# A new order of work between cross attention and feed forward, and weighings of the values in adjacent pairs

**Profiler page.** One profiled execution on the slowest core, in us unless ns is written; L12 is line 12 of the kernel. 1 busy time (PEld: TensorE's weight loads), 2 busy tenths in 40 slices (PEclk: granted clock), 3 DMA queues, 4 the chain that ended last, 5 costly groups with the idle time before them and its releaser, 6 DMA issues.

```text
span 1538.4 us, 25741 instructions
## 1 busy us (share of the span) xinstructions
PE 1502.7 (98%) x9310; PEld 1241.5 (81%) x9310; DVE 842.6 (55%) x1799; ACT 575.5 (37%) x1100; POOL 518.9 (34%) x368
## 2 busy tenths in 40 slices
PE   6999999999999999999999999999999989999998
PEld 5888888888888888888888778888887667887886
DVE  5643343334443334533344677666666898676767
ACT  4331212112211122111221266666666666444443
POOL 2441203004004003021040265444445767364543
PEclk9999999999999999999999999999999999999999
DMA  5110100101001001001000100000000000000001
GB/s 171 56 55 1 56 1 1 56 0 55 2 2 56 0 1 55 1 2 62 1 1 0 42 10 10 9 9 7 7 6 12 10 13 1 1 1 28 27 1 55
DMA packets 35326, 33.99 MB, mean 22 GB/s; under 512 B 12163, under 2 KB 27538, under 8 KB 35222
## 3 DMA queue, kind: packets, MB, share of 16 engines
q1 hardware_dynamic: 35222, 32.60, 6.6%
HBM read 27.87 MB, written 4.19 MB: 21 GB/s over the span
## 4 chain that ended last, share of the span: by engine, by line
PE 93%; DVE 4%; issue 1%; DMA 1%; ACT 1%; POOL 0%; SPq 0%; DVEq 0%; ACTq 0%
PE c_ps_g L2244 10%; PE a_kv_ps L50 8%; PE a_kv_ps L52 8%; PE a_kv_ps L51 8%; PE c_ps_y L2260 7%; PE b_ps_x L822 6%; PE a_q_ps L50 4%; PE a_q_ps L52 4%; PE a_q_ps L51 4%; PE a_last_ps L50 4%; PE a_last_ps L52 4%; PE a_last_ps L51 4%; PE a_kvm_ps L408 4%; PE a_num_ps L417 4%; PE b_ps_s L879 3%; PE b_ps_t L918 2%
## 5 line engine op out<-in xcount | busy, mean ns | idle before, releaser
L540 DVE COPY a_kv_diag<-a_kvm_ps 64x130 f32<-64x130 f32 x256 | 74.3, 290 | 451.8 <-PE a_kvm_ps L408 450.0
L2337 DVE SCALAR_TENSOR_TENSOR c_acc<-c_ps_g,c_gu_s,c_acc 128x512 f32<-128x512 f32 x264 | 192.3, 749 | 68.5 <-ACT c_acc L2311 34.9
L314 ACT ACTIVATE a_k_rows<-a_kv_ps 128x256 f32<-128x256 f32 x128 | 49.1, 384 | 398.3 <-PE a_kv_ps L52 398.3
L277 POOL TENSOR_TENSOR a_odd<-raw,ones 128x1024 fp32r<-128x1024 f32 (+1 forms) x12 | 29.2, 2464 | 270.4 <-PE a_last_ps L52 270.4
L563 DVE TENSOR_TENSOR x<-x,a_last_ps 128x512 f32<-128x512 f32 x128 | 88.0, 688 | 32.1 <-PE a_last_ps L52 31.7
L329 ACT ACTIVATE a_q_cols<-a_q_ps 128x512 f32<-128x512 f32 x64 | 38.2, 598 | 177.6 <-PE a_q_ps L52 177.6
L50 PE MATMUL a_kv_ps<-even,a_h_colsh 128*128 128x512 f32 x256 | 102.8, 402 | 0.0
L2244 PE MATMUL c_ps_g<-even,c_w_gu 128*128 128x512 f32 x288 | 94.3, 411 | 7.7 <-DVE c_acc L2337 2.9
L52 PE MATMUL a_kv_ps<-even,a_h_colsl 128*128 128x512 f32 x256 | 100.9, 394 | 0.0
L51 PE MATMUL a_kv_ps<-even,a_h_colsh 128*128 128x512 f32 x256 | 100.7, 394 | 0.0
L50 PE MATMUL a_kv_ps<-a_odd,a_h_colsh 128*128 128x512 f32 x256 | 100.2, 391 | 0.0
(11 more groups left out here) (400 smaller groups left out, 3981.9 us busy)
## 6 DMA issues: line engine op xcount, KB each, us to landing
raw<-in_L_attn_Wk SPq DMA_DIRECT2D x8, 512.0 KB, 4.8
raw<-in_L_attn_Wv SPq DMA_DIRECT2D x8, 512.0 KB, 6.4
raw<-in_L_attn_Wq SPq DMA_DIRECT2D x8, 512.0 KB, 3.7
raw<-in_L_attn_Wo SPq DMA_DIRECT2D x8, 512.0 KB, 7.3
x<-in_x SPq DMA_DIRECT2D x3, 1024.0 KB, 11.1
out_x<-x SPq DMA_DIRECT2D x3, 1024.0 KB, 4.2
normed<-in_ctx SPq DMA_DIRECT2D x16, 128.0 KB, 2.1
raw<-in_L_xattn_Wq SPq DMA_DIRECT2D x1, 1024.0 KB, 5.3
```

Source lines behind the costliest of these rows:

```text
L540: ins = dve.tensor_copy(kv_diag[p][at, :, AUG * e:AUG * (e + 1)], kvm_ps[at, 0:PAIRS * 2 * AUG].rearrange("p (j e) -> p j e", j=PAIRS) [:, ...
L2337: dve.scalar_tensor_tensor(acc, self.psum("group", n, q), self.gu_s[:, a, n % self.C, k:k + 1], acc, ALU.mult, ALU.add).then_inc(self.summ ...
```

**Timings so far.**

| what | value |
| --- | --- |
| time, median of 3 runs | 1542.62 us (1539.21 to 1543.46) |
| profiled execution, time and span | 1540.38 us, 1538.4 us |
| TensorE (PE) busy | 1502.7 us, 98% |
| VectorE (DVE) busy | 842.6 us, 55% |
| ScalarE (ACT) busy | 575.5 us, 37% |
| GpSimd (POOL) busy | 518.9 us, 34% |
| mean granted TensorE clock | 0.996 |
| busy of PE, DVE, ACT, POOL in 1060 to 1100 us | 40.00, 26.85, 24.62, 18.28 us, clock 1.00 |
| the same in 1240 to 1250 us | 6.14, 9.59, 4.16, 5.67 us, clock 0.83 |

**Computes.**

```python
x = x + linear_attention(layernorm(x))            # 32 heads of 64
# cross attention: 32 heads of 16, context 16 x 128 x 256, rotary positions on q and k
q = rope(layernorm(x) @ Wq); k, v = split(ctx @ Wkv); k = rope(k)
w = softmax(einsum('bqhd,bkhd->bhqk', q, k) / 4)
x = x + einsum('bhqk,bkhd->bqhd', w, v).reshape(b, n, 512) @ Wout + bout
# feed forward: weights packed as 4-bit floats, eight to a word, a scale for each 128 inputs
w_gu, w_down = dequant_fp4(gate_up_packed, gate_up_scales), dequant_fp4(down_packed, down_scales)
gate, up = split(layernorm(x) @ w_gu.T)           # 2 x 1408
y = (silu(gate) * up) @ w_down.T
x = x + y / sqrt(mean(y * y) + 1e-6)
```

**Change tried.** In the steady steps the weighing of set 0 moves from the end of one step to the next, so that sets 0 and 1 are weighed one right after the other, and set 2 moves down beside set 3. In the seam TensorE's, ScalarE's and VectorE's lists are reordered. The first four batches are normalised for the feed forward by ScalarE instead of GpSimd, the table of Silu is loaded at a set place, the scaling of a down chunk on GpSimd is one instruction instead of four, VectorE's decodings of chunks stand one place earlier (chunk 5 in the tail instead of in step 2), and the variances of batches 4 to 11 move out of the stretch between steps 2 and 3.

```diff
@@ -970,6 +970,8 @@
             self.logits(pe, s, p, 3)
         if finish:
             self.logits_t(pe, n, o, 2)
+            if not second:
+                self.weigh_values(pe, n, o, 0)
             self.weigh_values(pe, n, o, 1)
         if second:
             pe.wait_ge(self.q_cols_done, done(4 * s + 3))
@@ -992,8 +994,6 @@
             self.logits_t(pe, n, o, 3)
         if turn:
             self.logits(pe, m, o, 0)
-        if finish:
-            self.weigh_values(pe, n, o, 2)
         if attend:
             self.turn_max(pe, s, turn)
         if project:
@@ -1012,7 +1012,8 @@
         if attend:
             self.logits_t(pe, s, p, 0)
         if finish:
-            self.weigh_values(pe, n, o, 3)
+            for c in range(2, 4):
+                self.weigh_values(pe, n, o, c)
         if turn:
             self.turn_q(pe, m, o, 2)
             self.project_v(pe, m, o, 0, project)
@@ -1028,8 +1029,6 @@
             self.logits_t(pe, s, p, 1)
         if turn:
             self.logits(pe, m, o, 2)
-        if attend:
-            self.weigh_values(pe, s, p, 0)
         if turn:
             self.turn_q(pe, m, o, 3)
         if second:
@@ -1653,7 +1652,8 @@
         a, z = b - 1, b - 2
         self.logits(pe, a, 0, 3)
         self.logits_t(pe, z, 1, 2)
-        self.weigh_values(pe, z, 1, 1)
+        for c in range(2):
+            self.weigh_values(pe, z, 1, c)
         self.turn_last_q(pe, 0)
         self.turn_last_k(pe, 0)
         ffn.turn_scales(pe)
@@ -1662,11 +1662,11 @@
         self.logits(pe, b, 1, 0)
         self.weigh_values(pe, z, 1, 2)
         self.turn_max(pe, a, True)
+        ffn.turn_x(pe, 0)
         self.turn_last_q(pe, 1)
         self.turn_last_k(pe, 1)
-        ffn.turn_x(pe, 0)
+        self.weigh_values(pe, z, 1, 3)
         self.logits(pe, b, 1, 1)
-        self.weigh_values(pe, z, 1, 3)
         self.turn_last_q(pe, 2)
         pe.wait_ge(ffn.ln.lo_done, 1)
         self.project_v(pe, b, 1, 0, False)
@@ -1691,15 +1691,15 @@
         self.logits_t(pe, a, 0, 2)
         self.weigh_values(pe, a, 0, 1)
         ffn.turn_x(pe, 2)
+        ffn.turn_down(pe, 0)
         self.turn_out(pe, a, 0)
-        ffn.turn_down(pe, 0)
         self.logits_t(pe, a, 0, 3)
         self.weigh_values(pe, a, 0, 2)
         self.turn_max(pe, b, False)
         ffn.turn_x(pe, 3)
         self.weigh_values(pe, a, 0, 3)
+        ffn.turn_gate_up(pe, 1)
         self.turn_out(pe, a, 1)
-        ffn.turn_gate_up(pe, 1)
         ffn.start_step(pe, 0)
         for q in range(2):
             ffn.group(pe, 0, q)
@@ -1746,14 +1746,17 @@
         self.copy_q_cols(act, b, 1, 0)
         self.copy_k_cols(act, b, 1, 0)
         ffn.copy_scales(act)
+        ffn.normalise_early(act, 0)
         self.exponential(act, z, 3)
         self.copy_max(act, a)
+        ffn.x_high(act, 0)
         self.copy_q_cols(act, b, 1, 1)
         self.copy_k_cols(act, b, 1, 1)
-        ffn.x_high(act, 0)
+        ffn.normalise_early(act, 1)
         self.copy_out(act, z, 1)
         self.copy_q_cols(act, b, 1, 2)
         self.copy_k_cols(act, b, 1, 2)
+        ffn.normalise_early(act, 2)
         self.exponential(act, a, 0)
         self.copy_v(act, b, 1)
         self.attn_high(act, z)
@@ -1761,6 +1764,7 @@
         self.exponential(act, a, 1)
         self.copy_k_cols(act, b, 1, 3)
         ffn.x_high(act, 1)
+        ffn.normalise_early(act, 3)
 
         ffn.place_gate_up(act, 0)
         self.exponential(act, a, 2)
@@ -1782,6 +1786,7 @@
         self.copy_out(act, b, 0)
         ffn.place_gate_up(act, 2)
         self.exponential(act, b, 3)
+        ffn.load_silu(act)
         ffn.down_high(act, 2)
         self.copy_out(act, b, 1)
         for i in range(2):
@@ -1802,13 +1807,15 @@
         self.measure_output(dve, z - 1)
         ffn.start_vector(dve)
         self.scale_heads(dve, z, 0)
+        ffn.ln.factors(dve, 0)
         self.maxima(dve, b, 0)
-        ffn.code(dve, 0)
         ffn.x_low(dve, 0)
         self.maxima(dve, b, 1)
+        ffn.ln.variances(dve, 1)
         self.scale_heads(dve, z, 1)
+        ffn.code(dve, 0)
+        self.attn_low(dve, z)
         self.maxima(dve, b, 2)
-        self.attn_low(dve, z)
         ffn.code(dve, 1)
         ffn.x_low(dve, 1)
 
@@ -1817,31 +1824,33 @@
         self.split_max(dve, b)
         ffn.x_low(dve, 2)
         self.scale_heads(dve, a, 0)
-        self.measure_output(dve, z)
+        ffn.code(dve, 2)
         ffn.down_low(dve, 0)
         ffn.x_low(dve, 3)
+        self.measure_output(dve, z)
         self.scale_heads(dve, a, 1)
-        ffn.code(dve, 2)
+        ffn.code(dve, 3)
+        ffn.ln.variances(dve, 2)
         self.attn_low(dve, a)
         ffn.add_group(dve, 0, 2)
         ffn.down_low(dve, 1)
         ffn.add_group(dve, 0, 3)
-        ffn.code(dve, 3)
+        ffn.code(dve, 4)
         ffn.add_group(dve, 0, 4)
         self.add_output(dve, a)
         self.scale_heads(dve, b, 0)
         ffn.add_group(dve, 0, 5)
-        self.measure_output(dve, a)
         ffn.add_group(dve, 0, 6)
         ffn.down_low(dve, 2)
         ffn.add_group(dve, 0, 7)
+        self.measure_output(dve, a)
         self.scale_heads(dve, b, 1)
         for q in range(2, 4):
             ffn.add_group(dve, 1, q)
         self.attn_low(dve, b)
         for q in range(4, 6):
             ffn.add_group(dve, 1, q)
-        ffn.code(dve, 4)
+        ffn.code(dve, 5)
         self.add_output(dve, b)
         ffn.add_group(dve, 1, 6)
         ffn.down_low(dve, 3)
@@ -2101,7 +2110,7 @@
                 dve.wait_ge(self.coded, c)
             if c >= 2:
                 dve.wait_ge(self.gu_cast, c - 1)
-                dve.wait_ge(self.down_scaled, 4 * (c - 1))
+                dve.wait_ge(self.down_scaled, c - 1)
         for into, left, mask in ((self.codes[p], 9 - 4 * j, 0x0E000E00), (self.sign, 12 - 4 * j, 0x80008000)):
             op = ALU.logical_shift_left if left >= 0 else ALU.logical_shift_right
             ins = dve.tensor_scalar(into[:, j, :], self.packed[p][:, :].bitcast(U32), abs(left), mask, op, ALU.bitwise_and)
@@ -2134,11 +2143,10 @@
         pool.wait_ge(self.scales_copied, 2)
         if c >= 1:
             pool.wait_ge(self.down_turned, c)
-        for t in range(self.KT):
-            at = 2 * self.WG + t * self.WD
-            words = self.codes[c % 2][:, :, at:at + self.WD].bitcast(F16).rearrange("p j q -> p q j")
-            pool.tensor_scalar(self.down_rows[:, t, :].rearrange("p (q j) -> p q j", j=4), words,
-                               self.down_s[:, t, c:c + 1], None, ALU.mult).then_inc(self.down_scaled, 1)
+        words = self.codes[c % 2][:, :, 2 * self.WG:].bitcast(F16).rearrange("p j (t q) -> p t q j", t=self.KT)
+        pool.tensor_tensor(self.down_rows[:, :, :].rearrange("p t (q j) -> p t q j", j=4), words,
+                           self.down_s[:, :, c:c + 1].unsqueeze(3).to_broadcast([P, self.KT, P // 4, 4]), ALU.mult)\
+            .then_inc(self.down_scaled, 1)
 
     def turn_gate_up(self, pe, c):
         self.wait_bank(pe, "gu", c)
@@ -2155,7 +2163,7 @@
 
     def turn_down(self, pe, c):
         self.wait_bank(pe, "down", c)
-        pe.wait_ge(self.down_scaled, 4 * (c + 1))
+        pe.wait_ge(self.down_scaled, c + 1)
         for t in range(self.KT):
             mm = pe.transpose(self.psum("down", c)[:, t * P:(t + 1) * P], self.down_rows[:, t, :], self.ident[:, :])
         mm.then_inc(self.down_turned, 1)
@@ -2211,6 +2219,14 @@
             engine.wait_ge(ln.turned, b - 1)
         engine.tensor_scalar(ln.normed[:, b % 2, :], self.x[:, b, :], ln.mean_var[:, b, 0:1], ln.rstd[:, b:b + 1],
                              ALU.subtract, ALU.mult).then_inc(ln.norm_done, 1)
+
+    def normalise_early(self, act, b):
+        ln = self.ln
+        act.wait_ge(ln.shift_done, 1)
+        if b >= 2:
+            act.wait_ge(ln.turned, b - 1)
+        act.activation(ln.normed[:, b % 2, :], self.x[:, b, :], ACT.Identity, bias=ln.shift[:, b:b + 1],
+                       scale=ln.rstd[:, b:b + 1]).then_inc(ln.norm_done, 1)
 
     def x_psum(self, b):
         return self.psum("x", b).rearrange("p (k t) -> p k t", t=P)
@@ -2310,6 +2326,10 @@
             act.wait_ge(self.h_lo if a else self.h_made, n - 1)
         act.activation(self.acc[n % 2][:, a, :], self.psum("group", n, a), ACT.Copy,
                        scale=self.gu_s[:, a, n % self.C, 0:1]).then_inc(self.first_copied, 1)
+
+    def load_silu(self, act):
+
+        act.activation(self.attention.table_touch[:, :], self.minus_half[:, :], ACT.Silu)
 
     def silu(self, act, n):
         act.wait_ge(self.summed, self.SUMMED * n + 5)
@@ -2404,12 +2424,10 @@
     def vector_step(self, dve, n):
         tb, c = divmod(n, self.C)
         decodes = self.decodes(n + 2)
-        if n >= 1 and self.batch_turned(n - 1) is not None:
+        if n >= 1 and self.batch_turned(n - 1) is not None and not self.decodes(n + 1):
             self.x_low(dve, self.batch_turned(n - 1))
         self.add_group(dve, n, 2)
```

(20 more changed lines are left out.)

**Effect.** New time over old: 0.9976, so close to no change.

The changed kernel takes 1538.65 us (median of 12 executions, 1534.41 to 1543.08), the kernel before 1542.10 us (12 executions beside it). The medians are 3.45 us apart. The ratio is 0.9976, 95% interval 0.9966 to 0.9986, which is 3.7 us faster, with 2.2 to 5.2 us inside the interval. The forecast was 8 us.

A forecast was written before the change was run, and what follows sets the result against it. TensorE was taken to bound the kernel, held back by VectorE in the seam. Pairing 3, seam waits and clock 5, small waits 1, less 1 for collisions: 8 us faster, 1534.5 us, expected range 1529 to 1540.5 us.

The forecast's parts named there:

- main term: Seam to the feed forward: decoding and variances moved into earlier idle time take off 3.9 us of waits, perhaps 1 us of lowered clock; counted 5 us.
- the saving of the paired weighings: Steady cross attention: touching weighings pay the layout change once, 0.4 us a batch at best, counted half: 0.2 us, 3 us in all.
- the small waits in the seam between cross attention and feed forward: Before 1210 us and at step 2's start: ScalarE normalising, single scaling and early Silu table load shorten waits, 1 us gained.
- the collisions with GpSimd: Moved decodings now collide with GpSimd elsewhere: 1 us lost.
- The 2.93 and 0.93 us waits on VectorE go: Seam: TensorE's waits for an accumulator (2.93 us) and a down weight (0.93 us) vanish as chunk 5's decoding moves earlier.
- The 2.00 us wait for the last residual stays: Seam: TensorE's 2.00 us wait should stay, since a decoding still stands ahead of that addition.
- Perhaps 1 us of lowered clock: Seam: removing the 3.9 us of waits also saves perhaps 1 us of the lowered clock behind them.

**Why the prediction was too high.**

The forecast was 8 us faster; the medians are 3.45 us apart (1542.10 and 1538.65 us), and the ratio of 0.9976 (0.9966 to 0.9986) makes it 3.7 us. Direction and mechanism of the main term held. Three terms of the sum failed: the saving of the paired weighings (3 us, measured 0.2), the small waits in the seam between cross attention and feed forward (1 us gained, measured 3.1 us lost) and the collisions with GpSimd (1 us lost, measured 3.6 us with the clock). The main cause of the measured outcome: at steps 2 and 3 of the feed forward TensorE gains 8.0 us (26.93 to 18.88 us between the same two groups), and gives 6.7 us back around them, 3.1 us before and 3.6 us after. The decodings (unpackings of weight chunks) on VectorE moved ahead of work that TensorE waits for, and run into instructions of GpSimd beside which they take longer. Two of the causes were shown by taking them away: with the decoding of chunk 0 put earlier, 1.6 us of the stretch before came back, and with the scaling of a chunk on GpSimd as four instructions again, 1.1 us of the wait after. A further 1.6 us of the loss after is a fall of the clock, which one of these runs escaped with its wait unchanged. The rest of the 3.1 us before was not traced by a run.

**"The pairing saves 0.2 us a batch, 3 us in all": wrong, it is next to nothing.** The cost of a layout change was seen rightly and sized too high: two weighings side by side take 1.02 us instead of 1.15 us, so a pair saves 0.13 us and not 0.2, 0.26 us a batch instead of 0.4. The Trainium skill, "TensorEngine Tiling (Array Packing)", section Key Properties, says that changing the tiling mode drains TensorE; the 0.13 us a pair fit that, though the trace does not show a drain as such. But the weighings that moved away were the fillers under which two results came in. With the weighing of set 2 gone from its old place, the maxima are turned 0.58 us sooner in the list and their copy still waits for the exponential on ScalarE. With that of set 0 gone, the output projection follows the low half of its operand, which VectorE makes, by 0.05 us, where it had 0.52 us before. The ten steady batches went from 204.15 to 203.96 us. With the pairing alone they took 204.14 us, and the time stayed (ratio 0.9994, 0.9985 to 1.0004). One more product of the query projection ahead of the first of the two places brought them to 202.99 us, in one execution; the second place was not tried. The forecast halved the saving for these waits; it should have laid TensorE's new starts beside the ends on ScalarE and VectorE, where the slack, 0.1 and 0.5 us, was less than the 0.58 us of filler that went.

**"The 2.93 and 0.93 us waits on VectorE go": right.** They went to nothing and 0.36 us.

**"The 2.00 us wait for the last residual stays": wrong, to the better.** It fell to 0.83 us. A decoding still stands ahead of that addition, but it took 1.43 + 1.93 us against 3.61 + 0.96 us before. It falls otherwise beside GpSimd's instructions; that this is the reason was not tried.

**"Perhaps 1 us of lowered clock": too small.** Before, the clock fell to its lower level (1.2 GHz, the upper one is 2.4 GHz) twice in the seam, behind the waits of 2.00 and 2.93 us (windows of the kernel before: the columns are the window, its length, the busy time of the five engines, the granted clock, the share and rate of the DMA):

```profile
1226.00:1236.00 10.00, 8.00 (x36) 5.90 (x36) 8.37 (x16) 6.22 (x9) 5.51 (x6) 0.83 0.06 10
1244.00:1250.00 6.00, 5.07 (x21) 3.56 (x20) 5.71 (x25) 2.36 (x4) 2.71 (x5) 0.72 0.12 19
```

0.17 of 10 us and 0.28 of 6 us are at most 1.7 us each. After the change neither is there; with 4.7 us less of waits (5.86 to 1.19 us) this makes the 8.0 us. One came back, behind the new wait in step 4 (changed kernel):

```profile
1250.00:1260.00 10.00, 7.44 (x33) 5.95 (x34) 8.17 (x15) 3.65 (x6) 2.33 (x2) 0.83 0.06 10
```

0.17 of 10 us is at most 1.7 us. The kernel with chunk 0 decoded early had a wait of 2.90 us at the same place and kept the upper level (1.00 in 1250 to 1260 us); its stretch from there to step 9 was 1.6 us shorter. So the fall costs about 1.6 us, and it came in the one profiled execution and not in the other.

**"The small waits before 1210 us shorten, 1 us": wrong sign.** That stretch grew from 60.60 to 63.70 us. Normalising on ScalarE did free GpSimd (0.8 us on ScalarE a batch, about 2.2 on GpSimd before). But the decoding of chunk 0 moved later, past 4.3 us in which VectorE idles, and so GpSimd casts and scales chunk 0 just while VectorE decodes chunk 1. That decoding took 3.72 + 0.96 us against 2.42 + 0.96 us before, and behind it stand the low half of x and the maxima that TensorE waits for (0.51 and 1.01 us). The decodings of chunks 2 and 3, moved up, stand ahead of two more low halves that TensorE waits for (1.09 and 1.04 us). With chunk 0 decoded in VectorE's idle time, and nothing else changed, chunk 1 took 1.43 us, the first two waits vanished and the stretch shrank by 1.64 us. The waits of 1.09 and 1.04 us stayed; that the decodings of chunks 2 and 3 cause them is read from the order alone and no run moved them. With four scalings on GpSimd instead of one the second of these waits was 0.39 us and the first 1.34 us.

**"Decodings now collide with GpSimd elsewhere, 1 us": right in kind, too small.** In step 4 a pair of decodings took 2.57 us instead of 0.42 us, TensorE waited 2.87 us, and the low clock behind it cost about 1.6 us more. The single scaling instruction is part of it: as a tensor_tensor it follows another one, and each of the two decodings lasts until one of them ends. With four tensor_scalar instructions instead, which keep GpSimd busy for 3.08 us rather than 1.33 us, the pair took 1.45 us and TensorE waited 1.75 us. The clock stayed up in that profiled execution, but in a kernel with these four scalings and two more edits it fell behind a wait of 1.82 us, so a steady clock is not shown to be their doing. What holds VectorE back for those last 1.75 us was not isolated; ahead of them another pair of decodings takes 1.43 us, beside a tensor_tensor of 1.28 us on GpSimd. So part of the change that I had booked as help was a cost. The Trainium skill, "SBUF — State Buffer", section Who interferes with whom, has VectorE and GpSimd share a pair of ports as an exclusive lock, so that, where both want it, one of them waits for a whole instruction of the other. For tensor_tensor instructions of GpSimd the trace agrees (a decoding takes 1.27 us beside one of 1.28 us). Beside GpSimd's cast of 3.85 us, a tensor_scalar, it does not quite: of the seven decodings that began while the cast was busy, five took 0.25 us, one 0.56 us and one, of 1.08 us, lasted until the cast ended. There the measured rows decide.

What the change is worth beyond the sum: the three edits together (four scalings, one more product as filler, chunk 0 early) took 1531.61 us, ratio 0.9931 (0.9908 to 0.9953). So most of what the forecast missed could be had back by undoing or amending parts of the change, though with five executions between 1529.81 and 1537.33 us how much of that is clock stays open. The marked stretches account for 1.5 us, in one execution of each kernel, and the measured 3.7 us is more. As an estimate, about 2 us of it is left at equal clock and about 1.7 us goes with the clock: 35 executions of the kernel before, taken beside the experiments, had a mean granted clock of 0.9939 and 12 of the changed kernel 0.9956, and in both kernels the span moves by about 1 us for 0.001 of it; at a clock of 0.993 the spans were 1541.8 to 1542.9 us before and 1539.6 to 1540.4 us after. Whether the new order raises the clock or chance did is open: the mean was 0.9945 with the pairing alone and 0.9956 with the new seam alone, ten executions each, which points to the seam and does not prove it.

**What to carry to other kernels.**

Before work that looks like idle padding is moved on the engine that sets the pace, write down, for the results that TensorE takes next behind it, when they come in from the other engines. Where the slack is smaller than the filler that goes, the saving of a quarter of a microsecond a batch disappears, and no list of waits will name it. When work is moved ahead on a second engine, look at what the bound engine needs from that engine right behind it, and fill real idle time first. Merging instructions on GpSimd can make VectorE's instructions beside it longer even as it shortens GpSimd's own time. And before a gain is put down to an edit, look at the granted clock of the stretch: it fell in one kernel here and stayed up in another with the same wait.

**What the runs showed of the hardware that I had not expected.**

- A decoding of 0.25 us (tensor_scalar on VectorE) takes 1.27 us when a tensor_tensor of 1.28 us has just begun on GpSimd, and beside two such instructions back to back two decodings take 2.57 us. Beside four tensor_scalar instructions of 0.7 to 0.9 us, which replaced the second one, decodings went through at 0.24 to 0.25 us; beside four such instructions of the kernel before, at 1193 to 1195 us, eight decodings took 0.24 to 0.55 us each.
- The clock near 910 us differs between profiled executions with the same order of work. From the first turning of maxima to the second the changed kernel takes 17.3 us and the kernel with four scalings, whose list of TensorE is the same there, 15.8 us. The windows show why, first the changed kernel, then the other: TensorE is about as busy, and the clock was granted to 0.92 or to 1.00. A single span can be 1.5 us off for such a reason alone. In the two kernels with the filler it was 0.69, and the stretch took 21.1 us.

```profile
900.00:922.00 22.00, 19.80 (x175) 14.43 (x175) 19.99 (x31) 12.29 (x22) 13.63 (x9) 0.92 0.03 10
```

```profile
900.00:922.00 22.00, 19.93 (x221) 15.29 (x222) 20.38 (x29) 12.35 (x21) 15.02 (x10) 1.00 0.03 11
```

- TensorE waited 2.87 us in one kernel and 2.90 us in another at the same place, and the clock behind it was 0.83 in the one and 1.00 in the other (10 us windows).
